# Graph attention on one core: a column of ones, score rows through DRAM, residual products between attention steps, and a late store of counts

### What does this kernel compute?

```python
# network 0 (4 heads x 192, then 2 heads x 96) and network 2 (4 x 256, then 1 x 768): attention over edges
h = (x @ W).reshape(n, H, C)
s_src, s_dst = (h * a_src).sum(-1), (h * a_dst).sum(-1)
e = leaky_relu(s_src[src] + s_dst[dst], 0.2)
ee = exp(e - segment_max(e, dst)[dst])
alpha = ee / segment_sum(ee, dst)[dst]
out = segment_sum(alpha[:, :, None] * h[src], dst).reshape(n, H * C) + bias
# network 2 also: h = relu(layer_norm(out)) + (h0 @ Wr1 + br1), and layer_norm(out) + (h1 @ Wr2 + br2)
# network 1: two layers with normalised sums over edges; network 3: three layers with per-type means
```

### What does the change do?

- Counts: the fifth slice is stored by SyncE at the start of `finish_counts`, behind the barrier.
- `v` of `g2` and `g3` gets a column of ones; the sum of weights on GpSimd and its matmuls go. With 257 columns a PSUM bank of 512 holds one tile and 255 columns of another; the last two columns of four tiles go to the rest of a fifth bank, as matmuls of their own (`places`).
- Score, exponential and weight work in place in one ring `e` of six (four, five) slots, scores run two steps ahead (`LOOK`); the two rows are now `d_wide` and `d_rest`, of which only the second depends on the maximum.
- Rows for later heads are written to DRAM as single elements and read back to all partitions by DMA. For `g1` and `g3` the first head keeps diagonals. For `g0` and `g2` the first head is prepared in `split_products` (`transfers` on ScalarE, `first_head` on VectorE), among the products.
- PSUM banks rotate over passes. ScalarE divides; the bias is added by VectorE in the following `turn_rows` (`g0`, `g1`), by GpSimd to `v` ahead of the attention (`g2`, in `add_bias`), or by VectorE at the end as before (`g3`).
- The residual products leave `split_products` and are done in `attention` (`fill`) as single tiles after given steps: in `g2` one a step from the third on and three at each head's end; in `g3` six in the prologue, one at steps 1 to 6 of each pass and three at the ends of the first two.
- `turn_rows` takes rows with the column of ones in place, with statistics by head (four pieces in place of two for 1024 columns).

```diff
@@ count_matrices, SyncE
-                for g in range(5):
+                for g in range(4):
@@ finish_counts, SyncE
+                for r in range(REL):
+                    sp.dma_start(k.c_dram[r][:, :, 4 * N // 5:], k.counts[:, :, r, 4 * N // 5:]).then_inc(k.c_out, 16)
                 sp.wait_ge(deg_chain, 13)
@@ turn_rows, VectorE
+                        dve.tensor_tensor(ht[:, at:end, t * P:(t + 1) * P],
+                                          k.psum[0:size, bank, 0:(end - at) * P].rearrange("p (b n) -> p b n", n=P),
+                                          bias_cols[:, at:end].unsqueeze(2).broadcast_to([size, end - at, P]),
+                                          ALU.add).then_inc(taken, 1)
@@ split_products, GpSimd
+                    for t in range(NT):
+                        pool.wait_ge(dotted, before + 2 * len(job.dots) * (t + 1))
+                        pool.tensor_tensor(job.v[:, t], job.v[:, t], row, ALU.add).then_inc(shifted, 1)
@@ split_products, ScalarE, after tile t of job j
+                    if 0 < j < nj and t == 0:
+                        act.wait_ge(wide_made, j)
+                        for dst, src in ((rows.s_dram, k.parts[:, 0]), (rows.wide_dram, rows.wide)):
+                            act.dma_start(dst[nh * (j - 1):nh * j].rearrange("h (t p) -> p h t", p=P),
+                                          src[:, nh * (j - 1):nh * j],
+                                          allow_slow_non_contiguous=True).then_inc(rows.cols_written, 16)
+                    if j == 1 and t == 2:
+                        act.wait_ge(rows.cols_written, 32)
+                        act.dma_start(rows.s_row[:], rows.s_dram[0].partition_broadcast(P)).then_inc(rows.s_in, 16)
@@ split_products, VectorE, after tile t of job j
+                    if j == 1 and 4 <= t <= 8:
+                        dve.wait_ge(rows.s_in, 16)
+                        for i in (2 * t - 8, 2 * t - 7):
+                            dve.tensor_tensor_reduce(rows.scratch[:], k.mask[:, i], rows.s_row[:], 1.0, NEG, ALU.add, ALU.max,
+                                                     rows.top[:, i:i + 1]).then_inc(topped, 1)
@@ attention, SyncE
+                        if b == 4:
+                            write_rest(h + 1)
+                        if b == 5:
+                            read_rest(h + 1)
+                            if h + 2 < heads:
+                                read_s(h + 2)
@@ attention, VectorE
+                for m in range(total):
+                    if m + LOOK < total:
+                        scores(m + LOOK)
+                    weights(m)
+                    if b == 0 and p:
+                        take(p - 1)
+                    for f in at_step[m - 1] if m else []:
+                        finish(f)
+                        split_low(f + 2)
+                    for t in todo[3 * b:3 * b + 3]:
+                        largest(h + 1, t)
+                    if todo and b == (len(todo) - 1) // 3:
+                        rest(h + 1)
@@ attention, ScalarE
+                        act.activation(v[:, t, h, c + c0:c + c1], ps[0:P, bank, off:off + c1 - c0], ACT.Copy,
+                                       scale=rden[:, p % 2, t:t + 1]).then_inc(acc_read, 1)
@@ attention, TensorE
+                    for b in range(kb):
+                        for q, (l, r) in enumerate(((l_lo, w_hi), (l_hi, w_lo), (l_hi, w_hi))):
+                            ins = pe.matmul(ps[0:P, 6 + u, :w], l[:, u, b], r[:, n % RING, :w],
+                                            start=(q == 0 and b == 0), stop=(q == 2 and b == kb - 1))
+                for m in range(total):
+                    sums(m)
+                    for f in at_step[m]:
+                        product(f)
@@ build
-            v = keep("v2", [P, NT, 4, 256], F32, s)
+            v = keep("v2", [P, NT, 4, 257], F32, s)
-                gat("5", 4, 256, 256, columns(h_t), w["L2_W1"], w["L2_a_src1"], w["L2_a_dst1"], v,
-                    [Job(w["L2_Wr1"][:, c], "acc", bias=w["L2_br1"][c], fin="store", out=res_dram[:, c])
-                     for c in chunks(1024, 256)])
-            attention(nc, k, "g2", 4, 256, v, k.parts[:, :, 0:4], w["L2_b1"])
+                gat("5", 4, 256, 256, columns(h_t), w["L2_W1"], w["L2_a_src1"], w["L2_a_dst1"], v, w["L2_b1"], rows=rows2)
+                attention(nc, k, "g2", 4, 256, v, k.parts[:, :, 0:4], rows=rows2, given=3, slots=4,
+                          fill=([Job(w["L2_Wr1"][:, c], "acc", bias=w["L2_br1"][c], out=res_dram[:, c])
+                                 for c in chunks(1024, 256)], columns(h_t),
+                                {NT * h + b: 3 if b == 9 else 1 for h in range(4) for b in range(2, NT)}))
+                when = {NT * p + b: 1 for p in range(3) for b in range(1, 7)}
+                when.update({-1: 6, NT - 1: 3, 2 * NT - 1: 3})
```

751 lines of the change are left out of this document (532 added, 219 removed).

### Where does the old version spend its time?

One profiled execution on the slowest core, in us unless ns is written; L12 is line 12 of the kernel. 1 busy time (PEld: TensorE's weight loads), 2 busy tenths in 40 slices (PEclk: granted clock), 3 DMA queues, 4 the chain that ended last, 5 costly groups with the idle time before them and its releaser, 6 DMA issues. The chain is left out here.

```text
span 4185.2 us, 55827 instructions
## 1 busy us (share of the span) xinstructions
PE 3364.9 (80%) x21784; PEld 3171.7 (76%) x21785; DVE 2031.5 (49%) x3586; ACT 1111.9 (27%) x1905; POOL 627.7 (15%) x690
## 2 busy tenths in 40 slices
PE   7915677677799586776596953999999999999898
PEld 7814567667798485655485732999999999999898
DVE  6747697575332566997766865122223221221111
ACT  2302233232343232221233211222323221322212
POOL 0001000000110130444140301111111112120110
PEclk9956899578899798988698975999999999999999
DMA  1221000013112220000220023222332222221312
GB/s 25 49 57 36 4 1 3 7 35 98 47 37 64 96 69 9 0 1 25 74 68 5 1 75 102 60 69 76 91 94 80 67 65 64 77 64 50 99 55 68
DMA packets 241345, 216.24 MB, mean 52 GB/s; under 512 B 73955, under 2 KB 229641, under 8 KB 241058
## 3 DMA queue, kind: packets, MB, share of 16 engines
q1 hardware_dynamic: 128108, 146.79, 12.1%
q10 hardware_dynamic: 112950, 65.63, 5.6%
HBM read 178.58 MB, written 33.80 MB: 51 GB/s over the span
## 5 line engine op out<-in xcount | busy, mean ns | idle before, releaser
L1444 PE MATMUL psum<-v,g_wgt 125*125 125x256 f32 (+2 forms) x2600 | 543.5, 372 | 121.0 <-DVE g_wgt L1335 107.9
L1444 PEld LDWEIGHTS psum<-v,g_wgt 125*125 125x125 f32 x2600 | 474.9, 205 | 187.5 <-DVE g_wgt L1335 128.3
L2031 PE MATMUL psum<-p_w_hi,h_lo 128*125 128x384 f32 (+1 forms) x1680 | 533.6, 318 | 45.9 <-POOL p_w_lo L1800 32.3
L2032 PE MATMUL psum<-p_w_lo,h_hi 128*125 128x384 f32 (+1 forms) x1680 | 531.7, 316 | 0.0
L2034 PE MATMUL psum<-p_w_hi,h_hi 128*125 128x384 f32 (+1 forms) x1680 | 530.7, 316 | 0.0
L2092 PE MATMUL psum<-p_c_st,p_v_lo 125*128 125x312 f32 (+1 forms) x1800 | 510.0, 309 | 13.6 <-ACT p_c_st L1859 13.6
L2092 PE MATMUL psum<-p_c_st,p_v_hi 125*128 125x312 f32 (+1 forms) x1800 | 508.6, 308 | 0.0
L1859 ACT CAST p_c_st<-p_c 125x624 fp32r<-125x624 uint16 (+2 forms) x450 | 285.4, 679 | 397.6 <-DMA p_c<-c_dram 218.5
L1941 DVE TENSOR_TENSOR p_v_lo<-psum,p_v_hi 125x384 fp32r<-125x384 f32 (+1 forms) x210 | 109.0, 520 | 551.5 <-ACT p_v_hi L1875 551.5
L1798 POOL CAST p_w_hi<-p_w_raw 128x384 fp32r<-128x384 f32 (+1 forms) x212 | 99.0, 467 | 1754.8 <-PE psum L2034 593.1
L2031 PEld LDWEIGHTS psum<-p_w_hi,h_lo 128*125 128x125 f32 x1680 | 316.3, 188 | 51.4 <-POOL p_w_lo L1800 29.8
(11 more groups left out here) (215 smaller groups left out, 5776.4 us busy)
## 6 DMA issues: line engine op xcount, KB each, us to landing
p_c<-c_dram ACTq DMA_DIRECT2D x45, 761.7 KB
p_w_raw<-in_L_gnn_w_rel_dram SPq DMA_DIRECT2D x96, 192.0 KB
p_c<-c_dram ACTq DMA_DIRECT2D x30, 610.4 KB
p_c<-c_dram ACTq DMA_DIRECT2D x15, 766.6 KB
p_w_raw<-in_L_gnn_W_dram SPq DMA_DIRECT2D x84, 128.0 KB
c_dram<-counts SPq DMA_DIRECT2D x15, 610.4 KB
res_dram<-p_fin SPq DMA_DIRECT2D x70, 125.0 KB
p_scale<-inv_dram SPq DMA_DIRECT2D x54, 156.0 KB, 5.2
```

What stands on the lines that cost most here:

```text
L1444: ins = pe.matmul(acc(t), w[:, t * P:(t + 1) * P], v[:, b, h, c:c + wide], start=(b == 0 and first), stop=(b == NT - 1), skip_group_check= ...
L2031: pe.matmul(prod, lo[:, b, cols], w_hi[:, slot, :w], start=(b == 0), stop=False)
L2032: pe.matmul(prod, hi[:, b, cols], w_lo[:, slot, :w], start=False, stop=False)
```

### What were the times without the change?

| | us |
|---|---|
| median of 3 runs | 4191.46 |
| lowest, highest | 4185.73, 4194.74 |
| the profiled execution's own time | 4187.05 |
| its span in the trace | 4185.2 |

### What was predicted before the run?

TensorE was taken as busy 0.8 to 0.9 of the products, with VectorE pacing the attention loop. Terms summed to -144 us, from the median of 4191.46 to 4047 us; range 3985 to 4105.

### Did it help?

New time over old: 0.9862, so faster.

The changed kernel takes **4135.19 us** (median of 4 runs, 4126.66 to 4135.78) against 4189.67 us before (median of 4): ratio 0.9862, 95% interval 0.985 to 0.9875. It is faster, by 54 us, where 144 were forecast; the range of 3985 to 4105 does not hold it. The profiled execution took 4135.6 us with a span of 4133.7 (before: 4187.05 and 4185.2), so the two profiles differ by 51.5 us.

| stage | before us | after us | difference | forecast |
|---|---|---|---|---|
| counts and their finish | 269.5 | 253.8 | -15.8 | -13 |
| products of attention one | 88.2 | 103.8 | +15.6 | +17 |
| attention one | 247.0 | 210.6 | -36.4 | -56 |
| rows turned after attentions one and two | 20.2 | 29.3 | +9.1 | +3 |
| attention two | 124.9 | 114.2 | -10.6 | -19 |

The account below looks back on a forecast made before the run.

Parts of the forecast that it names:

- Last counts: Finish of the counts: the last three stores move behind the barrier, where VectorE had waited for SyncE; -13 us.
- Products ahead of attention one: Products before the first attention: ten maxima and ScalarE's DMA waits add +17 us, bounds +8 and +27.
- Attention one: First attention: earlier first score and cheaper heads without diagonals or division on VectorE, 191 against 247 us; -56 us.
- Attention two: Second attention: less bias waiting, one diagonal and row gone, and a shorter head one; -19 us.
- Biases: Turning of rows: VectorE adds biases in place of ScalarE at the same pace, after a small load; +3 us.
- Products of attention three: Products before the third attention: four residual jobs go, ten maxima and GpSimd's bias additions come in; -83 us.
- Attention three: Third attention, 257 columns with 40 product tiles inside: 345 against 328 us; +17 us, bounds -15 and +40.
- Products of attention four: Products before the fourth attention: three residual jobs of 32.3 us go; -96 us.
- Attention four: Fourth attention: product tiles inside, late first sum and ring refills, 276 against 192 us; +84 us, bounds +65 and +105.
- B: Rival: covers are worse, from tiles in attention three, late weights and first-head work; 4100 to 4110 us, chance 0.16.
- C: Rival: residual tiles in the attention steps run in series with VectorE's work; +238 us, 4285 us, slower, chance 0.02.
- D: Rival: attentions three and four run at the half clock seen in attention two's products, eating the 144 us; chance 0.03.

Follow-up runs that it names:

- the last experiment: On the changed kernel: five earlier edits combined, plus SyncE instead of ScalarE issuing first-head row transfers and head two's shifts read earlier in attention one; 4067.42 us.
- the queue turned round: Changed kernel, but SyncE issues the biases and first weights of product tiles ahead of the two scattered writes in the attentions; 4122.05 us, ratio 0.985.

### Why was the prediction wrong?

The sign and most mechanisms hold. The step that failed is the sizing of the waits between engines and queues, in six terms, always on the same side. The forecast took the sum of each engine's work and the larger of two as the pace, with 1 to 6 us for the meetings. The largest single misses are the start of attention three (26 forecast, 40.1 measured), the work of head one in the products of attention three (20 forecast, 42 measured) and head one of attention one (38 forecast, 49.1 measured). Two mechanisms were named only as signs of being wrong and did occur: scores that wait for the rest row, and TensorE waiting for `w_lo` at the changes of weights in attention four.

*Last counts* (-13, measured -14 to -16) **right**, shown alone.

*Products ahead of attention one* (+17, measured +15.6) **right**, in size and in kind: it is the chain of transfers, by the last experiment.

*Attention one* (-56, measured -36.4). Three terms were short. The first score was to come at 21 us; it comes at 28.1. The row that the first maxima need is the third of SyncE's four broadcasts of 625 KB; it is usable 21.9 us into the stage, where 14.5 were forecast at "4 us each", from a row of 375 KB. Head one was to take 38 us by VectorE's six maxima; it takes 49.1 from its first score to its pass end. VectorE works for 43.6 of them without a gap: the 38 of the forecast, and 5.6 for the first three scores and the first weight of head two, which stand ahead of the division. Then it waits 5.5 for TensorE, whose last eight steps run at 3.46 us and could start only at 518.12, behind VectorE's maxima. Heads two and three take 48.6 and 48.0 in place of 45.5, of which 4.2 and 3.6 are VectorE's waits for the rest row and the last sum; 1 us a head was forecast. "VectorE gapless" does not hold: it idles 5.5, 1.3 and 1.3 us at the divisions and 2.9 and 2.3 at first scores.

*Attention two* (-19, measured -10.6): head one was to fall by 13 us and falls by 2.7, from 56.5 to 53.8 from first score to pass end, 2.4 of it the wait for head two's rest. That was read from the traces; only this wait was tried (it grew to 5.4 with two maxima a step). *Biases* (+3, measured +9.1) and *statistics* (+2, measured +4.7) were under-sized and not tried apart either.

*Products of attention three* (-83, measured -59.7). The removal of four jobs and the biases (3 to 5) stand. Head one's work was to cost 20 us and cost 42 (167.1, less 120.8 for the four jobs and 4 for the biases). Of these, 19 come back in this stage when the maxima move to a job whose row has landed, and 9.7 when SyncE issues the writes; in that last kernel 15.6 are left (140.4 less 124.8), near the 15 of the maxima. The forecast put the ten maxima at 15 us and the waiting at 5; it left out that ScalarE stands still while it waits and issues, in each of three jobs, and that it also waits for a scattered write to land ahead of the broadcast.

*Attention three* (+17, measured +42.6). Its steady step is 7.32 us, forecast 7.4; its price per step was right. The start was 40.1 in place of 26. The forecast had the right list (two broadcasts, 2500 elements, four bias rows) and priced it at 20 us; VectorE was released from the bias rows after 33.4. With the queue turned round the first sum comes at 25.2, near the forecast's 26, and without tiles and their biases at 7.9: most of this start is one wait that stands earlier in VectorE's program than it has to. Moving it behind the first scores was not tried; by the difference between 25.2 and 7.9 it could give up to 17 us more, an estimate. The passes took 321 in place of 314, the burst at the turns, and the tiles behind the last pass 9.5 in place of 5.

*Products of attention four* (-96, measured -97.6) **right**.

*Attention four* (+84, measured +97.7, inside its bounds of 65 to 105). The first sum comes at 59.8 (56 forecast), the steady steps are 8.04 and 7.17 us as forecast (5.2 or 4.33, plus 2.86). The refill was named at 2 x 3.5 and cost 5.9 and 4.6, more than half of it the lower clock behind waits of 2 to 3 us (a mean of 0.66 and 0.70 granted over 10 us). The rest, some 7 us, lies at the starts of the passes (the first two sums run 13.03 us in place of 10.4, behind 8.8 us of idle TensorE) and was not tried apart. No row stood behind the forecast's "3 of DMA" for a pair of weight blocks; in the trace the first pair lands 8.1 us after its issue (2117.72 to 2125.83) and later blocks 2.1 us after theirs (2129.14 to 2131.21).

Of the rivals, *B* came nearest and was still short: it named the late weights (+15) and the upper bounds of head one's work (+20), and not the queue. *C* (the tiles in series) is refuted, since a steady step is TensorE's 7.32 us. *D*: the half clock of rows 12 is still there in attention two's products and did not spread; the granted clock of attentions three and four is 0.91 and 0.92, the falls lying at starts, turns and refills. The range was too narrow in two ways. Its bounds were added as independent ones, and its upper end of 4105 leaves out part of the 4100 to 4110 of *B*. But even added straight the stated upper bounds (10, 27, 23 and 21 us) end at 4128, under the 4135.19 measured: attention one, attention two and the biases had no bounds at all, and missed by 20, 8 and 6.

### What carries over to other kernels?

Where engines meet (a division that waits for the last sum, a bank that must be emptied, a weight behind a burst, a score that waits for a row on its way through DRAM), the period is neither engine's sum of work: follow one turn instruction by instruction, and price each meeting by it. For every transfer list what stands ahead of it on its queue, and for every wait ask whether its first user is really the next instruction: a bias that only the first tile needs held a whole stage. Give every term a bound, and when several terms lean on the same kind of cover, add their errors, not their squares. Work moved under another loop must be compared with the same work outside: here the trade lost 16 us in one stage, where one wait put too early cost 32, and gained 6 in another.

### What did the runs show of the hardware that was not expected?

Two scattered writes of 1250 four-byte elements each took SyncE 12.2 us to issue directly behind two broadcasts of 625 KB (1546.38 to 1558.61), and 2.3 us when they came later in the stage (1572.13 to 1574.39 in the run with the queue turned). The four contiguous bias rows behind them were usable 19 us after the queue came to them (the queue at 1558.66, VectorE released at 1577.67); with the order turned, VectorE was released 17 us after the stage's first transfer was issued (1540.52 to 1557.59). A wait of TensorE of only 2.1 us in all, behind a stretch that was busy for 10.00 of 10 us, brought the mean granted clock of the next 10 us to 0.66, and cost 5.9 us; without the wait it stayed at 1.00. In the other direction, attention two's products stay at the lower of the two levels (0.50, 1.2 GHz) for 40 us in which TensorE is busy all the time (710 to 750 after the change, 740 to 780 before):

```profile
720.00:730.00 10.00, 10.00 (x49) 10.00 (x49) 3.92 (x19) 2.41 (x5) 0.00 (x0) 0.50 0.00 0
```

Its operands have 96 rows; why it does not rise was not tried.
